# A gated state-space and feed-forward block: the products du*B by TensorE matmuls of 64 rows

## The diff under test

A `mix` is made of matmuls that contract 64 tokens. Tokens 0 to 63 of a chunk lie on partitions 0 to 63 for states 0 to 7 and on partitions 64 to 127 for states 8 to 15. Each half of the rows writes its own PSUM bank, and the halves alternate in the order. A group takes its states from both halves of the 16. The diagonals are 64 wide, which halves `bd` and what goes through DRAM. `duT` has four transposes of 128x128 per half (overlapping by 64 tokens) and one copy of 512 columns. The convolution of item 1 goes from VectorE to TensorE (`convp`). D*u is made by ScalarE (`ud`) and added by transposes. The Newton steps (`xmr`, `outscale`) and three quarters of item 0's diagonals go to GpSimd. The clip and the factors of 127 of the two quantizations are folded into reductions and ScalarE scales. The orders of all engines are new.

```diff
...
+Q = P // 2
+CHUNKS = L // Q
+NH = NS // 2
...
-        return P * (i // 2), P, 2 * GN * (i % 2), 2 * GN
-    return 0, L, GN * i, GN
-DIAG = (4, 4, 4, 4)
...
+        return P * (i // 2), P, GN * (i % 2), GN
+    return 0, L, GN // 2 * i, GN // 2
...
+        warm/0.1 inproj/0.0 inproj/0.1 warm/0.2 inproj/1.0 xdbl/0.0 convp/1.0 convp/1.1 dtproj/0.0 dtproj/0.1 xdbl/1.0
+        warm/0.3 bT/0.0 duT/0.0 duT/0.1 mix0/0.0 warm/0.0 mix1/0.0 mix0/0.1 inproj/2.0 inproj/3.0 mix1/0.1 warm/0.4
+        mix0/0.2 warm/0.5 skip/0.0 sum0/0.0 sum0/0.1 sum1/0.0 mix1/0.2 xdbl/2.0 xdbl/3.0 dtproj/1.0 dtproj/2.0
+        dtproj/3.0 mix0/0.3 szT/0.0 mix1/0.3 duT/1.0 sum1/0.1 duT/1.1 sum0/0.2 mix0/1.0 mix1/1.0 sum1/0.2 sum0/0.3
...
+        tab/0.0 tap/0.0 tap/0.1 u/0.0 gates/0.0 u/0.1 tap/1.0 u/1.0 u/1.1 tab/0.1 soft/0.0 soft/0.1 tab/0.2 nega/0.0
+        duT/0.0 decay0/0.0 duT/0.1 decay1/0.0 decay0/0.1 xrs/0.0 decay1/0.1 tap/2.0 ud/0.0 decay0/0.2 tap/3.0
+        decay0/0.3 decay1/0.2 tab/0.3 u/2.0 z/0.0 u/3.0 z/1.0 z/2.0 z/3.0 tab/0.4 soft/1.0 soft/2.0 soft/3.0 tab/0.5
...
+        conv/0.0 conv/0.1 lowc/0.0 xstat/0.0 lowc/1.0 du/0.0 du/0.1 bT/0.0 bd/0.0 scan0/0.0 scan1/0.0 scan0/0.1
+        conv/2.0 scan1/0.1 conv/3.0 scan0/0.2 lowc/2.0 lowc/3.0 scan1/0.2 scan0/0.3 scan1/0.3 scan0/1.0 scan1/1.0
...
+        dcw/1.0 dcw/1.1 w_res/0.0 w_res/0.1 w_lo/0.0 w_lo/0.1 w_res/0.2 bd/0.1 bd/0.2 bd/0.3 w_res/0.3 out0/0.0
+        out1/0.0 out0/0.1 xmr/0.0 w_lo/0.2 out1/0.1 w_lo/0.3 out0/0.2 du/1.0 out1/0.2 out0/0.3 out1/0.3 du/2.0
...
-PRODUCTS = ("w_res", "w_lo", "du", "mul0", "mul1", "out0", "out1", "gated")
+PRODUCTS = ("dcw", "bd", "xmr", "outscale", "w_res", "w_lo", "du", "out0", "out1", "gated")
+CONV_PE = (1,)
...
-    d_dram = nc.dram_tensor("b_diag", (P * (HALVES * NS * P + 1),), fp32, kind="Internal").ap()
-    d_rows = d_dram[0:P * HALVES * NS * P].rearrange("(l c n m) -> l c n m", l=P, c=HALVES, n=NS)
-    d_diag = d_dram.rearrange("(l w) -> w l", l=P)[0:HALVES * NS * P, :].rearrange("(c n m) l -> m n c l", c=HALVES, n=NS)[0]
+    wide = NH * Q
+    d_dram = nc.dram_tensor("b_diag", (2 * L * (wide + 1),), fp32, kind="Internal").ap()
+    d_half = [d_dram[r * L * (wide + 1):(r + 1) * L * (wide + 1)] for r in range(2)]
+    d_diag = [t.rearrange("(l w) -> w l", l=L)[0:wide, :].rearrange("(n x) l -> x n l", n=NH)[0] for t in d_half]
+    d_rows = [t.rearrange("(c z) -> c z", c=CHUNKS)[:, 0:Q * wide].rearrange("c (j g m) -> j c g m", j=Q, g=NG)
+              for t in d_half]
...
-        bd = sb("bd", [P, NG, HALVES, GN, P])
-        duT = sb("duT", [P, 2, HALVES, DI])
+        bd = sb("bd", [P, CHUNKS, NG, GN // 2 * Q])
+        duT = sb("duT", [P, 2, HALVES, CHUNKS, P])
...
+        bT = sb("bT", [P, CHUNKS, NH])
...
+            if name == "dcw":
+                eng.wait_ge(l_sm, 16)
+                eng.wait_ge(ident_ok, 3)
+                E.tensor_tensor(dcw[:, i], identf[:, :].unsqueeze(1).broadcast_to([P, TAPS, P]),
+                                sm[:, S_TAP + TAPS * i:S_TAP + TAPS * (i + 1)].unsqueeze(2).broadcast_to([P, TAPS, P]),
+                                ALU.mult).then_inc(dcw_ok, 1)
+            elif name == "bd":
+                eng.wait_ge(ident2_ok, 1)
+                eng.wait_ge(free["dve"], emptied("bT", b, 0))
+                sn = GN // 2
+                E.tensor_tensor(bd[:, :, i].rearrange("p c (n m) -> p c n m", n=sn),
+                                ident2[:, :].unsqueeze(1).unsqueeze(1).broadcast_to([P, CHUNKS, sn, Q]),
+                                bT[:, :, sn * i:sn * (i + 1)].unsqueeze(3).broadcast_to([P, CHUNKS, sn, Q]),
+                                ALU.mult).then_inc(bd_ok[i], 1)
...
+            elif name == "outscale":
+                hs = slice(i, i + 1) if b == BATCH - 1 else slice(0, HALVES)
+                y, v, t = grs[:, b, hs], gv[:, b, hs], gos[:, b, hs]
+                eng.wait_ge(grs_ok, b + 1 + i)
+                for h in tiles(b, i):
+                    eng.wait_ge(gc_ok[h], b + 1)
+                if b == 0:
+                    eng.wait_ge(gates_ok, 1)
+                link(E.tensor_scalar(v, ssq[:, b, hs], 1.0 / HID, EPS, ALU.mult, ALU.add))
+                link(E.tensor_tensor(t, y, y, ALU.mult))
+                link(E.tensor_tensor(t, t, v, ALU.mult))
+                link(E.tensor_scalar(t, t, gates[:, 2:3], gates[:, 3:4], ALU.mult, ALU.add))
+                link(E.tensor_tensor(y, y, t, ALU.mult))
+                E.tensor_tensor(t, gam[:, b, hs], y, ALU.mult).then_inc(gos_ok, 1)
...
+                for l0, n in ((0, L), (L, Q)):
+                    E.tensor_tensor(du[:, b, hs, l0:l0 + n], dt[:, b, hs, 0:n], u[:, b, hs, 0:n], ALU.mult).then_inc(du_ok[b], 1)
...
-                    sp.dma_start(bd[:, i], d_rows[:, :, GN * i:GN * (i + 1), :]).then_inc(b_got[i], 16)
+                        sp.wait_ge(m_full[h], 2 * (NG * (b - 1) + i + 1))
+                    for r in range(2):
+                        sp.dma_start(bd[r * Q:(r + 1) * Q, :, i], d_rows[r][:, :, i]).then_inc(b_got[i], 16)
...
+                elif name == "u" and b in CONV_PE:
+                    act.wait_ge(work_full, full("convp", b, i))
+                    act_fn(u[:, b, i], bank("convp", b, i)[:, 0:L], ACT.Silu,
+                           bias=sm[:, S_CB + i:S_CB + i + 1]).then_inc(free["act"], 1)
...
+                elif name == "ud":
+                    await_u(act, b, HALVES - 1)
+                    if b == 0:
+                        act.wait_ge(work_full, full("inproj", BATCH - 1, 0))
+                    else:
+                        act.wait_ge(ud_free, b)
+                    for h in range(HALVES):
+                        last = act_fn(ud[:, h], u[:, b, h], ACT.Copy, scale=sm[:, S_D + h:S_D + h + 1])
+                    last.then_inc(ud_ok, 1)
...
-                    d_ps = bank("duT", b, i).rearrange("p (c h d) -> p c h d", c=HALVES, h=HALVES)
-                    dst = duT[:, p].rearrange("p c (h d) -> p c h d", h=HALVES)
                     act.wait_ge(work_full, full("duT", b, i))
                     if b >= 2:
-                        for h in range(HALVES):
-                            act.wait_ge(m_full[h], mixed(NG * (b - 1) - 1))
-                    hs = slice(chans(b, i)[0], chans(b, i)[-1] + 1)
-                    act_fn(dst[:, :, hs], d_ps[:, :, hs], ACT.Copy).then_inc(free["act"], 1)
+                        act.wait_ge(m_full[i], 2 * NG * (b - 1))
+                    act_fn(duT[:, p, i].rearrange("p c d -> p (c d)"), bank("duT", b, i), ACT.Copy).then_inc(free["act"], 1)
...
+                    link(act_fn(fs[:, b, ts], fr[:, b, ts], ACT.Copy, scale=127.0))
                     for t in tiles(b, i):
-                        act_fn(xq[:, t], xn[:, t], ACT.Identity, scale=fs[:, b, t:t + 1],
+                        act_fn(xq[:, t], xn[:, t, 0:L], ACT.Identity, scale=fs[:, b, t:t + 1],
                                bias=const[:, 2:3]).then_inc(xq_ok, 1)
+                    for t in tiles(b, i):
+                        last = act_fn(finv[:, b, t:t + 1], fam[:, b, t:t + 1], ACT.Copy, scale=frs[:, b, t:t + 1])
+                    last.then_inc(finv_ok, 1)
...
+                    dve.wait_ge(grs_ok, b + 1 + (i if b == BATCH - 1 else 0))
+                    link(V.tensor_reduce(gam[:, b, i:i + 1], gw[:, i], AX.X, ALU.max, apply_absolute_value=True))
+                    V.reciprocal(gr[:, b, i:i + 1], gam[:, b, i:i + 1]).then_inc(gc_ok[i], 1)
...
+                elif name == "convp":
+                    pe.wait_ge(dcw_ok, i + 1)
+                    pe.wait_ge(free["act"], emptied("inproj", b, 0))
+                    ps = claim(name, b, i)
+                    for s in range(TAPS):
+                        last = T.matmul(ps[:, s:L], dcw[:, i, TAPS - 1 - s], xc[:, p, i, 0:L - s],
+                                        start=(s == 0), stop=(s == TAPS - 1))
+                    last.then_inc(work_full, 1)
...
                 elif name == "bT":
                     pe.wait_ge(free["dve"], emptied("xdbl", b, 0))
                     ps = claim(name, b, i)
-                    for c in range(HALVES):
-                        last = T.matmul(ps[:, c * NS:(c + 1) * NS], low[:, p, c * P:(c + 1) * P],
-                                        identf[0:LOWC, BROW:LOWC], start=True, stop=True)
+                    for r in range(2):
+                        for c in range(CHUNKS):
+                            last = T.matmul(ps[r * Q:(r + 1) * Q, c * NH:(c + 1) * NH], low[:, p, c * Q:(c + 1) * Q],
+                                            identf[0:LOWC, BROW + r * NH:BROW + (r + 1) * NH], start=True, stop=True)
                     last.then_inc(work_full, 1)
                 elif name == "duT":
                     ps = claim(name, b, i)
-                    pe.wait_ge(du_ok, i + 1 if b == 0 else b + HALVES)
-                    for h in chans(b, i):
-                        for c in range(HALVES):
```

(102 more changed lines are left out.)

335 lines of the change are left out of this document (138 added, 197 removed).

## What the kernel has to compute

```python
def _L0_xattn_ref(hidden_states, z, in_proj_w, conv_w, conv_b, x_proj_w, dt_proj_w, dt_proj_b, A_log, D):
    x = jnp.einsum('bld,ed->bel', hidden_states, in_proj_w)
    xc = conv(x, conv_w)                      # 4 taps, causal, each channel by itself
    x = silu(xc + conv_b[None, :, None])
    dt_low, Bm, Cm = jnp.split(jnp.einsum('bdl,ed->bel', x, x_proj_w), [8, 24], axis=1)
    dt = jax.nn.softplus(jnp.einsum('brl,dr->bdl', dt_low, dt_proj_w) + dt_proj_b[None, :, None])
    A = -jnp.exp(A_log)
    def step(state, inp):
        d, b, c, u = inp
        state = state * jnp.exp(d[..., None] * A) + (d * u)[..., None] * b[:, None, :]
        return (state, jnp.einsum('bdn,bn->bd', state, c))
    y = scan(step)                            # over the 256 tokens
    return swap((y + D[None, :, None] * x) * silu(z))
def _L0_ffn_ref(x, w13, w2, norm_w):
    x1, x3 = jnp.split(jnp.einsum('bsd,fd->bsf', _quant_input(x), w13), 2, axis=-1)
    inner = _rmsnorm(jnp.square(jax.nn.relu(x1)) * x3, norm_w, NORM_EPS)
    return jnp.einsum('bsh,dh->bsd', _quant_input(inner), w2)
x = x + jnp.tanh(g_xattn[0]) * _L0_xattn_ref(ctx_1024, _layernorm(x), ...)
x = x + jnp.tanh(g_ffn[0]) * _L0_ffn_ref(_layernorm(x), ...)
```

## Baseline

| | |
|---|---|
| time, median of 3 | 172.06 us (172.01 to 172.31) |
| the profiled execution | 171.11 us, span 169.3 us |
| busy PE / PEld | 160.9 us (95%) / 127.9 us (76%) |
| busy DVE / ACT / POOL | 136.9 (81%) / 134.9 (80%) / 107.9 us (64%) |
| granted TensorE clock | 0.998 |
| chain that ended last | PE 88%, DVE 6%, DMA 3% |

### One profiled run, no edit

The page is one execution under the profiler, slowest core; times in us unless marked ns, Lnnn a source line. Parts: engine busy times, 40 slices in busy tenths (PEclk is TensorE's granted clock), DMA queues, the critical chain, the costliest instruction groups (busy, mean ns, idle before and its releaser), DMA issues.

```text
span 169.3 us, 3127 instructions
## 1 busy us (share of the span) xinstructions
PE 160.9 (95%) x1050; PEld 127.9 (76%) x1050; DVE 136.9 (81%) x210; ACT 134.9 (80%) x327; POOL 107.9 (64%) x72
## 2 busy tenths in 40 slices
PE   5769889999999999999999999999999999999993
PEld 5548767987889898988788975855685768787882
DVE  0699999998989988990989997889999787746741
ACT  3446998999599849959389995989999997688940
POOL 4232319998989998099999489449999249030000
PEclk9999999999999999999999999999999999999999
DMA  4999854698075579816269740600000001001011
GB/s 111 347 373 402 269 199 11 136 286 333 0 220 118 92 165 380 302 58 128 6 176 314 251 135 0 225 25 0 4 2 2 0 0 33 2 31 62 4 62 62
DMA packets 21745, 22.54 MB, mean 133 GB/s; under 512 B 13337, under 2 KB 14818, under 8 KB 21602
## 3 DMA queue, kind: packets, MB, share of 16 engines
q1 hardware_dynamic: 21442, 22.20, 43.7%
q10 hardware_dynamic: 288, 0.16, 0.3%
HBM read 19.09 MB, written 3.26 MB: 132 GB/s over the span
## 4 chain that ended last, share of the span: by engine, by line
PE 88%; DVE 6%; DMA 3%; issue 1%; SPq 1%; ACT 1%
PE m_ps L925 33%; PE w_ps L979 17%; PE y_ps L949 17%; PE w_ps L995 10%; DMA ctxT<-in_ctxT 3%; PE w_ps L891 2%; PE w_ps L875 2%; DVE xc L719 2%; PE w_ps L883 2%; PE w_ps L986 2%; PE y_ps L937 2%; DVE xstat L749 2%; DVE bd L741 1%; PE w_ps L958 1%; PE w_ps L905 1%
## 5 line engine op out<-in xcount | busy, mean ns | idle before, releaser
L398 POOL TENSOR_TENSOR hb<-hb,cs 128x1024 f32<-128x1024 f32 x31 | 72.9, 2371 | 11.4 <-DVE hb L778 11.1
L778 DVE TENSOR_TENSOR_SCAN hb<-dA,m_ps 128x1024 f32<-128x1024 f32 x32 | 72.2, 2274 | 4.0 <-PE m_ps L925 1.6
L590 ACT ACTIVATE dA<-dt,nega 128x255 f32<-128x255 f32 (+1 forms) x160 | 58.9, 453 | 4.8 <-DVE hb L778 4.8
L925 PE MATMUL m_ps<-bd,duT 128*128 128x256 f32 (+1 forms) x224 | 60.4, 413 | 0.8 <-issue 0.7
L925 PEld LDWEIGHTS m_ps<-bd,duT 128*128 128x128 f32 x224 | 40.7, 190 | 10.5 <-issue 5.8
L949 PE MATMUL y_ps<-identf,hb 128*128 128x128 f32 x256 | 31.2, 273 | 0.0
L949 PEld LDWEIGHTS y_ps<-identf,hb 128*128 128x128 f32 x256 | 28.9, 141 | 1.7 <-issue 0.5
L979 PE MATMUL w_ps<-wT,xqT 128*128 128x352 bf16 x64 | 20.3, 317 | 0.0
L979 PE MATMUL w_ps<-wres,xqT 128*128 128x352 bf16 x64 | 20.2, 316 | 0.0
L979 PE MATMUL w_ps<-wlo,xqT 128*128 128x352 bf16 x64 | 19.9, 310 | 0.0
L422 POOL TENSOR_TENSOR gw<-gg,normw 128x704 f32<-128x704 f32 x7 | 11.8, 1687 | 12.7 <-DVE gg L820 6.7
(11 more groups left out here) (98 smaller groups left out, 214.7 us busy)
## 6 DMA issues: line engine op xcount, KB each, us to landing
cs<-c_rows SPq DMA_DIRECT2D x16, 512.0 KB, 6.6
bd<-b_diag SPq DMA_DIRECT2D x12, 512.0 KB, 5.7
b_diag<-hb SPq DMA_DIRECT2D x1, 2048.0 KB, 12.7
wT<-in_wT SPq DMA_DIRECT2D x2, 704.0 KB, 7.3
x<-in_x SPq DMA_DIRECT2D x1, 1024.0 KB, 6.7
out<-fin SPq DMA_DIRECT2D x8, 128.0 KB, 1.7
wT<-in_wT SPq DMA_DIRECT2D x1, 768.0 KB, 8.5
ctxT<-in_ctxT SPq DMA_DIRECT2D x1, 384.0 KB, 4.2
```

Of the source, the lines that this page charges most:

```text
L398: E.tensor_tensor(h_g, h_g, cs[:, s0:s0 + sn, l0:l0 + ln], ALU.mult).then_inc(hc_end if (b, i, h) == OUT_END else hc_ok[h], 1)
L590: last = act_fn(dA_g[:, s, 1:ln], dt[:, b, h, l0 + 1:l0 + ln], ACT.Exp, scale=nega[:, h, s0 + s:s0 + s + 1])
L778: V.tensor_tensor_scan(hb[:, k % 3, h], decays, inputs, 0.0, ALU.mult, ALU.add).then_inc(scan_ok[h], 1)
L925: last = T.matmul(m_q[:, :, c * P - l0:(c + 1) * P - l0], duT[:, p, c, h * P:(h + 1) * P], bd[:, (s0 + sn // 2 * q) // GN, c, n0:n0 + sn / ...
```

## Forecast, written ahead of the run

TensorE bounds the kernel before; shorter mixes leave it about 140 us, so ScalarE bounds with 145 us of work plus idle 8.8 us early, about 3 at the end and some 3 in hand-overs: 162 us, range 154 to 168.5.

## Measured

The edit saved 4.6% of the run time.

The changed kernel takes 164.03 us (163.43 to 164.42), the kernel before 172.03 us beside it: a ratio of 0.9539 (95% interval 0.9490 to 0.9587), 8 us less. All ratios are to the kernel before.

What follows compares the result with a forecast made beforehand.

Steps and rivals of the forecast that it cites:

- TensorE bounds the kernel before, and the mixes are its largest part: Kernel before: TensorE busy 160.9 of 169.3 us; 32 mix units at 1.73 us each, about 55 us.
- A mix takes 0.87 + 0.1 us if the halves run side by side, for 24 us saved: TensorE's mixes: about 0.87 us each plus 0.1 us for changing the array's shape; 32 x 0.76 = 24 us less.
- my allowance: TensorE's mixes: 0.1 us allowed for each mix to change the shape of the array.
- TensorE then has about 140 us of work: TensorE: 24 us less, plus 3.4 us convolution and 1.8 us duT transposes, skips 1.7 us cheaper; about 140 us.
- its 3.4: Convolution added to TensorE: eight matmuls of 256 columns at about 0.43 us each, 3.4 us.
- ScalarE becomes the bound, with 145 us: ScalarE takes on ud, longer duT copies and some 25 small operations, about 10 us, reaching 145 us and bounding.
- VectorE sheds 10 us and is no bound: VectorE: sheds about 10 us of work and does not bound the changed kernel.
- The other side: the weight loads come one after the other, 1.75 us a mix, 175 us: Mixes: 16 serial weight loads prevent overlap, 1.75 us a mix, about 175 us; chance of slower by over 0.2% 0.09.

## Afterwards

### Why the prediction was right, and where it was off

I said 162 us (154 to 168.5); it is 164.0, against 172.0 before. The main cause is the form of the mixes together with work taken off VectorE: a mix takes 1.09 us in place of 1.73, and neither this nor the rest of the change alone makes the kernel more than 2% faster. The steps, one by one.

**TensorE bounds the kernel before, and the mixes are its largest part.** Right. What decided the outcome is the form of the mixes: with the matmuls of the two halves of the rows one after the other, and nothing else changed, the changed kernel took 173.3 us and not 164.0; with mixes of 128 rows in it, 174.3 us. The new head, the moved work and the new orders alone are thus worth nothing, even a loss of 1.2% against the kernel before.

**A mix takes 0.87 + 0.1 us if the halves run side by side, for 24 us saved.** The mechanism was right, the size a bit large. A mix takes 1.09 us between other work and 1.0 in a row, against 1.73 before, so 32 x 0.64 = 20.5 us are saved. The Trainium skill (TensorEngine Tiling (Array Packing), Key Properties) says that row tiles work in parallel and that a change of the tiling mode drains the engine; the first agrees with 1.0 against 1.73, and the 0.09 us between a mix by itself and one in a row is of the order of my allowance for the second, but no run shows the drain alone.

**TensorE then has about 140 us of work.** It has 150.4. 3.5 us of the difference are the mixes. Another part is the clock: from 39.4 to 46.3 us it is granted at half, 1.2 GHz, which the kernel before never had while it worked, and 6.8 us at half speed are some 3.4 us of work too much. The other 3.5 us or so are not accounted for; the added convolution (3.7 us) is close to its 3.4. What stood before the fall were two projections of 80 columns and three of 9 rows in a row, with pauses of 1.3 and 0.4 us. Pauses aren't needed for it: with one half of each mix after the other there were none, and the clock fell too. Little of it reaches the end: a kernel with the fall put off by 2.2 us and one with it shortened from 6.8 to 3.4 us ended within 0.3% of the changed kernel. None was without it.

**ScalarE becomes the bound, with 145 us.** Mostly right. It has 142.3 us, and the chain that ended last is 43% ScalarE, 29% TensorE. But it is a bound by 3 us only. Taking 16 us of decays away before 98 us won 2.9 us, taking 9.3 us away behind it won 2.9 us too, and there TensorE was busy 20.0 of 20 us at once. The changed kernel is one in which ScalarE, TensorE and perhaps the transfers of the diagonals (10% of that chain) are nearly as long as each other; that the transfers are the next limit was not shown.

**VectorE sheds 10 us and is no bound.** It shed 14, and it's no bound now, but the step hid a condition that the prediction didn't state. With the mixes of 64 rows put into the kernel before and all else left, only 2.0% were won (169.0 us). Of the 20 us that the shorter mixes save by this count (TensorE's busy time fell by 13.6), 3 reached the end: VectorE and GpSimd were both busy above 19 of 20 us in two of the stretches. With the Newton steps and three quarters of item 0's diagonals back on VectorE, the changed kernel lost 5.4 us of its 8 (169.0 us), and with the scales of the quantization on VectorE 6.8. So the shorter mixes need a VectorE with less work. Both kernels with work put back kept the new orders otherwise, and no run has the moved work in the old orders, so how much of the gain is due to the orders stays open.

**The other side: the weight loads come one after the other, 1.75 us a mix, 175 us.** The price was near: with the halves not in turns it was 1.64 us a mix and 173.3 us. The mechanism wasn't the loads. Within one half the matmul instructions began 0.11 us apart at 128 columns and 0.22 us apart at 256, behind weight loads of one and the same shape (0.19 us each), so the columns set the pace of a half, and what is lost is that the halves no longer overlap. With four instructions to a half and not eight they overlapped in either order (1.07 us both).

**What no part of the prediction had:** small operations on VectorE can be expensive beside GpSimd's large ones. In the kernel before three such operations took 0.8 to 1.4 us where their like take 0.16, some 3 us in all. The same work in other places and forms costs more: with the factors of 127 and the products for the quantization on VectorE in the new orders, five operations took 0.9 to 2.2 us, VectorE's work rose by 9.6 us and the time by 6.8. The kernel before had products of this kind at 0.14 us each, so that loss is the price of this placing and not a part of the 8 us that the change won.

### What to carry to other kernels

If a matmul's contraction can be cut into two halves of 64 rows with a PSUM bank each, issue the halves in turns; in fp32 this took 37% off a group of sixteen instructions here, and issued half by half it took 5% off. With only four instructions to a half the order didn't matter. Before cutting the engine that bounds, look at the next ones in the same stretches: here VectorE was busy 14.8 of 15 us and in four of the six later stretches 17.9 to 19.1 of 20, and the cut paid 2% until its work was moved and the orders were made anew. Count a small VectorE operation with two SBUF inputs, or a scaling of two columns, beside a busy GpSimd as up to the length of GpSimd's instruction, not as its own.

### What the runs showed of the hardware

- Sixteen fp32 matmul instructions (two to a matmul) of 64 rows and 128 columns, alternating between the halves of the rows and two banks: 1.0 us in a row, 1.09 us between matmuls of 128 rows; the same ones, one half first: 1.64 us; eight of 128 rows and 256 columns: 1.73 us.
- Eight instructions of 64 rows and 256 columns: 1.07 us, in turns or half by half. Instructions of one half begin 0.11 us apart at 128 columns and 0.22 at 256.
- A VectorE product of two SBUF tensors of two columns, begun while a GpSimd product of 128x1024 ran, took 2.24 us and ended with it. Scaling one SBUF tensor of two columns was held too (1.8 and 2.1 us, 0.17 without); of one column it was not (0.15 in all four cases). Reciprocals and scans with an operand in PSUM were not.
- The granted clock of TensorE fell to 0.50 in a stretch in which TensorE was busy without a gap, behind projections of 80 columns and 9 rows. TensorE's timeline of the run with one half after the other (the clock falls at 41.7 us, in the first mix):

```profile
36.05 1.95 PE L897 MATMUL w_ps<-u,xpwT 128*80 128x256 f32 x8
37.94 3.06 PE L905 MATMUL w_ps<-low,dtwT 9*128 9x256 f32 x12
40.92 2.43 PE L941 MATMUL m_ps<-bd,duT 64*128 64x128 f32 x16
43.28 1.11 PE L976 MATMUL w_ps<-identf,sz 128*128 128x128 f32 x4
44.32 3.09 PE L941 MATMUL m_ps<-bd,duT 64*128 64x128 f32 x16
```

The mix at 44.32 takes 3.0 us to the next start, one at the upper level 1.64. Why the clock fell just there stays open: in the kernel before the same projections stand between mixes and sums, and its clock stays at 1.00.
